# Layer 1's experts: the narrow chunk's guard with two-tensor operations, the last expert's additions on VectorE, and the first expert's rows loaded in two pieces

## What was changed

- The guard's step 1 of the narrow chunk: three operations of VectorE with two constants each (`tensor_scalar`) become three that take one constant from a column in SBUF, broadcast over the chunk as a second tensor (`scalar_tensor_tensor`). The wide chunks keep the operations that they had.
- The additions of `rows_rest` to the last expert's three chunks go from GpSimd to VectorE, which makes each behind the chunk's guard; GpSimd waits for them and sends. For that GpSimd's last pair of experts comes out of the loop.
- The rows of the first expert come in two loads: 512 of them, then the other 768. TensorE starts on the first 512 when their load is in. Behind the first up unit it turns the second chunk, and behind the fourth the third chunk; before, both turns came behind the fourth.
- A semaphore that nobody waits for is dropped.

```diff
--- before.py
+++ after.py
@@ -122,7 +122,7 @@
     gam = sb("gamma", [P, 1])
     bet = sb("beta", [P, 1])
     alp = sb("alpha", [P, 1])
-    eps = sb("eps", [P, 3])
+    eps = sb("eps", [P, 6])
     nought = sb("nought", [P, 1])
     bn = sb("batch_norm", [P, 16])
     gw0 = sb("gate0", [P, E])
...
@@ -324,6 +324,7 @@
         "rows_ok")
     carried, fill_ok, base_out = sems("pool_carried", "fill_ok", "base_out")
     scat = sems("rows_scattered_even", "rows_scattered_odd")
+    rA_first, added_ok = sems("rows_norm_first_in", "rest_added_by_dve")
     rA_in, rB_in, v_in, out_ok = (sems(f"{n}_even", f"{n}_odd") for n in ("rows_norm_in", "rows_rest_in", "l1_w_in", "out_ok"))
     b1_ok, ut_ok, uH_ok, uL_ok = sems("l1_biases_ok", "slots_transposed", "slots_hi_ok", "slots_lo_ok")
     up1, relu1, hi1, lo1, down1 = sems("up1_ok", "relu1_ok", "hi1_ok", "lo1_ok", "down1_ok")
@@ -596,8 +597,10 @@
             for q in range(2):
                 sp.wait_ge(wsp_out[q], 16 * (E + E))
             sv = slots.rearrange("(e t p) r -> e p t r", e=E, p=P)
+            sp.dma_start(rA[0][:, 0:TPB], sv[0, :, 0:TPB, 0:C]).then_inc(rA_first, 16)
             for q in range(2):
-                sp.dma_start(rA[q][:], sv[q, :, :, 0:C]).then_inc(rA_in[q], 16)
+                t = slice(TPB * (1 - q), ST)
+                sp.dma_start(rA[q][:, t], sv[q, :, t, 0:C]).then_inc(rA_in[q], 16)
                 for i in range(GR):
                     t = slice(TPB * i, TPB * i + WIDTH[i] // P)
                     sp.dma_start(rB[q][:, t], sv[q, :, t, C:ROW]).then_inc(rB_in[q], 16)
@@ -729,16 +732,19 @@
 
             pool.wait_ge(base_out, 16 * NS * NB)
 
-            def send(j, first):
+            def send(j, first, last=False):
                 sent = [0, 0]
                 for k in range(TB1):
                     q, k0, w, p = k // GR, k % GR * TPB, WIDTH[k % GR] // P, k % 2
-                    pool.wait_ge(z_ok, TB1 * j + k + 1)
-                    if not first or k >= 2:
-                        pool.wait_ge(out_ok[p], j * (16 * SENT[p]) + 16 * sent[p])
-                    nc.gpsimd.tensor_tensor(zo[:, p, 0:w], z2[:, p, 0:w], rB[q][:, k0:k0 + w, 0:C],
-                                            ALU.add).then_inc(zo_ok, 1)
-                    pool.wait_ge(zo_ok, TB1 * j + k + 1)
+                    if not last or k < GR:
+                        pool.wait_ge(z_ok, TB1 * j + k + 1)
+                        if not first or k >= 2:
+                            pool.wait_ge(out_ok[p], j * (16 * SENT[p]) + 16 * sent[p])
+                        nc.gpsimd.tensor_tensor(zo[:, p, 0:w], z2[:, p, 0:w], rB[q][:, k0:k0 + w, 0:C],
+                                                ALU.add).then_inc(zo_ok, 1)
+                        pool.wait_ge(zo_ok, TB1 * j + k + 1)
+                    else:
+                        pool.wait_ge(added_ok, k - GR + 1)
                     carry_pool(pool, TB1 * j + k)
                     for t in range(w):
                         nc.gpsimd.indirect_dma_start(
@@ -749,8 +755,9 @@
                     sent[p] += w
 
             send(0, True)
-            with pool.Fori(1, E // 2) as j:
+            with pool.Fori(1, E // 2 - 1) as j:
                 send(j, False)
+            send(E // 2 - 1, False, last=True)
 
 
         @block.scalar
@@ -1054,6 +1061,8 @@
                 nc.vector.memset(ones[:], 1.0)
                 nc.vector.memset(mean_of[:], 1.0 / C)
                 nc.vector.memset(carry[:], 0.0).then_inc(slot_ok, 1)
+                for i, v in enumerate((-BIG, BIG, 0.0)):
+                    nc.vector.memset(eps[:, 3 + i:4 + i], v)
                 ch(nc.vector.memset(scanm[:], 1.0))
                 nc.vector.memset(scanm[:, :, 0:1], 0.0)
                 dve.wait_ge(iotas, 10 + 3 * NS)
...
@@ -1510,6 +1519,21 @@
                     dve.wait_ge(down1, n - 3)
                 tt(h1L[:, i, 0:w], h1[:, i, 0:w], part(h1H[:, i, 0:w]), ALU.subtract).then_inc(lo1, 1)
 
+            def z2_free(n):
+                if isinstance(n, int) and n == GR * E - 1:
+                    dve.wait_ge(added_ok, 1)
+                else:
+                    dve.wait_ge(zo_ok, n - 1)
+
+            def bound(i, w):
+                return eps[:, 3 + i:4 + i].unsqueeze(2).to_broadcast([P, w, C])
+
+            def add_rest(n, k):
+                q, k0, w, p = k // GR, k % GR * TPB, WIDTH[k % GR] // P, k % 2
+                dve.wait_ge(z_ok, n + 1)
+                dve.wait_ge(out_ok[p], (E // 2 - 1) * (16 * SENT[p]) + 16 * sum(WIDTH[m % GR] // P for m in range(p, k, 2)))
+                tt(zo[:, p, 0:w], z2[:, p, 0:w], rB[q][:, k0:k0 + w, 0:C], ALU.add).then_inc(added_ok, 1)
+
             def guard(step, n, turn, k, first):
 
 
@@ -1522,12 +1546,19 @@
                     dve.wait_ge(rB_in[q], 16 * GR * turn + 16 * GR)
                     tt(a, ps[:, 7, 0:w * P].rearrange("p (t c) -> p t c", c=C),
                        rB[q][:, k0:k0 + w, C:C + 1].to_broadcast([P, w, C]), ALU.mult).then_inc(z1_ok, 1)
+                elif step == 1 and w < TPB:
+                    dve.wait_ge(z1_ok, n + 1)
+                    stt(z4[:, 0:w], a, 0.0, bound(0, w), ALU.is_lt, ALU.mult)
+                    stt(z3[:, 0:w], a, 0.0, bound(2, w), ALU.mult, ALU.is_equal)
+                    if not first:
+                        z2_free(n)
+                    stt(z2[:, p, 0:w], a, 0.0, bound(1, w), ALU.is_gt, ALU.mult).then_inc(zs_ok, 1)
                 elif step == 1:
                     dve.wait_ge(z1_ok, n + 1)
                     ts(z4[:, 0:w], a, 0.0, -BIG, ALU.is_lt, ALU.mult)
                     ts(z3[:, 0:w], a, 0.0, 0.0, ALU.mult, ALU.is_equal)
                     if not first:
-                        dve.wait_ge(zo_ok, n - 1)
+                        z2_free(n)
                     ts(z2[:, p, 0:w], a, 0.0, BIG, ALU.is_gt, ALU.mult).then_inc(zs_ok, 1)
                 elif step == 2:
                     dve.wait_ge(zs_ok, n + 1)
@@ -1548,6 +1579,8 @@
                     step, back = (0, 1) if f == FC1 - 1 else (f + 1, 2)
                     if not first or k >= back:
                         guard(step, TB1 * j + k - back, j if k >= back else j - 1, (k - back) % TB1, first and k - back < 2)
+                        if last and step == 3 and k - back >= GR:
+                            add_rest(TB1 * j + k - back, k - back)
                     if not (last and q):
                         if v == 5:
                             biases(2 * j + q + 1, 1 - q, first and q == 0)
@@ -1563,8 +1596,10 @@
             rest1(EU1 * E - 1, 3, WIDTH[-1], False)
             for step in range(1, 4):
                 guard(step, GR * E - 2, E // 2 - 1, TB1 - 2, False)
+            add_rest(GR * E - 2, TB1 - 2)
             for step in range(4):
                 guard(step, GR * E - 1, E // 2 - 1, TB1 - 1, False)
+            add_rest(GR * E - 1, TB1 - 1)
 
 
         @block.tensor
@@ -1776,8 +1811,11 @@
             ranks(NB - 1)
 
 
-            def slots_t(e, turn, q, k):
-                pe.wait_ge(rA_in[q], 16 * turn + 16)
+            def slots_t(e, turn, q, k, leading=False):
+                if leading:
+                    pe.wait_ge(rA_first, 16)
+                else:
+                    pe.wait_ge(rA_in[q], 16 * turn + 16)
                 pe.wait_ge(uL_ok, GR * e + k)
                 transposes(6, lambda t: rA[q][:, TPB * k + t, :], WIDTH[k] // P, ut_ok)
 
@@ -1821,11 +1859,12 @@
                     if f == 1 and (not first or k):
                         turn_y1(TB1 * j + k - 1, (k - 1) % TB1)
 
-            slots_t(0, 0, 0, 0)
-            for u in range(LAG):
+            slots_t(0, 0, 0, 0, leading=True)
+            up1_(0, 0, True)
+            slots_t(0, 0, 0, 1)
+            for u in range(1, LAG):
                 up1_(0, u, True)
-            for k in range(1, GR):
-                slots_t(0, 0, 0, k)
+            slots_t(0, 0, 0, 2)
             experts1(0, first=True)
             with pe.Fori(1, E // 2 - 1) as j:
                 experts1(j)
```

More of the change, by code:

```diff
@@ L301, in build @@
     ext_ok, ext_out = sems("tile_extras_ok", "tile_extras_out")
-    rt_ch, rt_max, rt_exp, sel0_ok, rank0_ok, cw_ok, pos_ok, tab_ok, posy_ok = sems(
+    rt_ch, rt_max, rt_exp, sel0_ok, rank0_ok, cw_ok, pos_ok, tab_ok = sems(
         "route0_chain", "route0_max", "route0_exp", "route0_chosen", "route0_ranks", "route0_weights", "slots0_ok",
-        "tile_table_ok", "y_rows_of_tokens_ok")
+        "tile_table_ok")
     slots_filled = nc.alloc_semaphore("slots_filled")
@@ L1264, in y_rows @@
                 stt(posy[:, h].rearrange("p k b g -> p k (b g)"), flat, float(h * (TH * N - HROWS)), tacc0[:],
-                    ALU.add, ALU.add).then_inc(posy_ok, 1)
+                    ALU.add, ALU.add)
             def x1(b):
```

## The program it belongs to

```python
def _L1_ffn_ref(h, gate_w, gate_b, w1, b1, w2, b2):
    C = max(1, math.ceil(CAPACITY_FACTOR * T / E))          # 1280 rows for each of 8 experts
    ...
    buf = jnp.zeros((E, C, D), dtype=h.dtype).at[idx, pos_safe].set(x, mode='drop')
    hmid = jax.nn.relu(jnp.einsum('ecd,edf->ecf', buf, w1) + b1[:, None, :])
    ybuf = jnp.einsum('ecf,efd->ecd', hmid, w2) + b2[:, None, :]
    y_tok = ybuf[idx, pos_g] * (prb * kept)[:, None]
    y = jnp.nan_to_num(y_tok.reshape(B, L, D), nan=0.0, posinf=10000.0, neginf=-10000.0)
    return y
...
t = t + _L1_ffn_ref(_ln_t(t), ...)
```

## The kernel as it stood

| | before |
|---|---|
| median of 3 runs | 790.16 us (789.07 to 791.59) |
| the profiled execution's own time | 792.95 us |
| its span in the profile | 791.1 us |
| mean granted TensorE clock | 0.852 of full speed |
| busy share of the span | TensorE 71%, VectorE 71%, ScalarE 66%, GpSimd 62% |
| the chain that ended last | TensorE 30%, GpSimd 19%, VectorE 15%, issue 15% |

### One profiled run, no edit

The page is one execution under the profiler, slowest core; times in us unless marked ns, Lnnn a source line. Parts: engine busy times, 40 slices in busy tenths (PEclk is TensorE's granted clock), DMA queues, the critical chain, the costliest instruction groups (busy, mean ns, idle before and its releaser), DMA issues.

```text
span 791.1 us, 12155 instructions
## 1 busy us (share of the span) xinstructions
PE 564.7 (71%) x2809; PEld 451.1 (57%) x2809; DVE 563.6 (71%) x1705; ACT 524.4 (66%) x931; POOL 487.9 (62%) x504
## 2 busy tenths in 40 slices
PE   0369945534459999999977988738803999999960
PEld 0257735433447777887755766627602777777750
DVE  4765528999958776777984899838820788888890
ACT  7947626756558888999975767717610877777740
POOL 5510211777777772177777776777772177777774
PEclk9979975555579999999997998978955999999985
DMA  9966789957159999899953575427835134555410
GB/s 206 200 135 161 195 241 304 325 140 248 58 162 305 367 357 346 275 319 326 317 194 90 181 260 171 152 94 240 266 93 151 34 107 133 163 150 148 124 38 6
DMA packets 123590, 153.90 MB, mean 195 GB/s; under 512 B 16340, under 2 KB 91451, under 8 KB 122384
## 3 DMA queue, kind: packets, MB, share of 16 engines
q1 hardware_dynamic: 109520, 125.44, 54.4%
q0 software_dynamic: 13824, 27.87, 10.9%
q10 hardware_dynamic: 192, 0.02, 0.0%
HBM read 80.42 MB, written 70.42 MB: 191 GB/s over the span
## 4 chain that ended last, share of the span: by engine, by line
PE 30%; POOL 19%; DVE 15%; issue 15%; SPq 8%; DMA 6%; ACT 5%; POOLq 1%; DVEq 0%; ACTq 0%
POOL rows_back L696 9%; PE banks L1574 8%; PE banks L1575 6%; PE banks L1576 6%; POOL l_rows_scratch L683 6%; PE banks L1580 5%; SPq L424 4%; POOL slots_scratch L712 3%; DMA tile_rows<-l_rows_scratch 3%; DVE l_hidden_lo L1511 2%; PE banks L1717 2%; DVE l_z_neg L1527 2%; DMA edge_lo<-x_lo 1%; DVE ln_stats L1079 1%; ACT x_norm L791 1%
## 5 line engine op out<-in xcount | busy, mean ns | idle before, releaser
L696 POOL DMA_INDIRECT rows_back<-l_y_scratch,y_rows_of_tokens x128 | 138.6, 1083 | 73.5 <-issue 44.0
L683 POOL DMA_INDIRECT l_rows_scratch<-rows,slots x128 | 129.4, 1011 | 63.5 <-issue 63.5
L744 POOL DMA_INDIRECT out_x<-l_out,rows_rest x80 | 85.7, 1071 | 27.3 <-issue 27.3
L861 ACT ACTIVATE hidden<-banks,tile_w 128x512 f32<-128x512 f32 x92 | 63.2, 689 | 21.2 <-PE banks L1576 11.8
L712 POOL DMA_INDIRECT slots_scratch<-rows_out,slot x64 | 63.7, 995 | 19.5 <-issue 18.6
L1717 PE MATMUL banks<-image_hi,conv_w_sign 128*128 128x512 f32 x144 | 65.9, 458 | 1.5 <-DVE image_lo L1401 1.5
L1305 DVE TENSOR_TENSOR tile_x_lo<-banks,tile_x_hi 128x512 fp32r<-128x512 f32 x46 | 31.8, 691 | 45.4 <-ACT tile_x_hi L852 45.3
L1717 PE MATMUL banks<-image_lo,conv_w_sign 128*128 128x512 f32 x144 | 63.8, 443 | 0.0
L1511 DVE TENSOR_TENSOR l_hidden_lo<-l_hidden,l_hidden_hi 128x512 fp32r<-128x512 f32 (+1 forms) x96 | 59.8, 623 | 5.5 <-ACT l_hidden_hi L1003 5.4
L1021 ACT ACTIVATE l_hidden<-banks,l_biases 128x512 f32<-128x512 f32 (+1 forms) x96 | 59.7, 622 | 4.9 <-PE banks L1576 4.3
L1328 DVE TENSOR_TENSOR hidden_lo<-hidden,hidden_hi 128x512 fp32r<-128x512 f32 x92 | 59.6, 689 | 0.0
(11 more groups left out here) (273 smaller groups left out, 1833.8 us busy)
## 6 DMA issues: line engine op xcount, KB each, us to landing
tile_w<-l_weights_scratch SPq DMA_DIRECT2D x46, 518.0 KB, 5.4
tile_rows<-l_rows_scratch SPq DMA_DIRECT2D x46, 272.0 KB, 4.5
l_y_scratch<-y_rows SPq DMA_DIRECT2D x46, 256.0 KB, 5.2
slots_scratch<-empty_row SPq DMA_DIRECT2D x8, 1290.0 KB
l_weights_scratch<-l_w_split SPq DMA_DIRECT2D x16, 512.0 KB, 5.0
l_w_parts<-l_weights_scratch SPq DMA_DIRECT2D x8, 1024.0 KB, 6.8
rows_norm<-slots_scratch SPq DMA_DIRECT2D x8, 640.0 KB, 4.5
conv_w_raw<-in_L_conv_weight SPq DMA_DIRECT2D x4, 1152.0 KB, 16.4
```

The costliest lines, as they stand in the source:

```text
L683: nc.gpsimd.indirect_dma_start(out=xs, out_offset=bass.IndirectOffsetOnAxis(ap=pos[:, k, b, g:g + 1], axis=0), in_=rowb[:, b, g, :], in_of ...
L696: nc.gpsimd.indirect_dma_start(out=back[:, b % HALF, k, g, :], out_offset=None, in_=ys[0:(h + 1) * TH * N, :], in_offset=bass.IndirectOffs ...
L744: nc.gpsimd.indirect_dma_start(out=out_rows, out_offset=bass.IndirectOffsetOnAxis(ap=rB[q][:, k0 + t, C + 1:C + 2].bitcast(U32), axis=0), ...
L861: nc.scalar.activation(hb[:, 2 * q + f, :], ps[:, 2 * q + f, :], ACT.Gelu, bias=part(W[r][:, 2 * F0 + f:2 * F0 + f + 1])).then_inc(gelu_ok, 1)
```

## Timing with the edit

The edit saved 0.7% of the run time.

The kernel took 784.23 us (median of 6 runs, 781.65 to 789.00) beside 789.61 us for the kernel before, measured with it. The ratio is 0.993, with a 95% interval of 0.9913 to 0.9947: faster by about 5.5 us (4.2 to 6.9).

A forecast was written before the change was run, and what follows sets the result against it. TensorE and VectorE pace each other in steady state, GpSimd just behind; in the last expert GpSimd alone sets the end. Start -2.0, end -3.1 and guard +1.0 sum to -4.1 us: 786.0 us, range 781.0 to 788.8.

The forecast's parts named there:

- the three signs: Experts at the kernel's end: start faster by 2.0 us, end faster by 3.1 us, guard slower by 1 us.
- the start: First expert's load and TensorE's second chunk turn: 1.2 us off the load, about 0.8 us off ScalarE's wait, -2.0 us.
- the end: Last expert: GpSimd's additions of 1.19, 1.21 and 0.71 us between its sends all leave the path, -3.1 us.
- the guard: Narrow chunk's guard on VectorE: the wait stays, three operations each last about 0.14 us longer, partly offset; +1 us.
- the load: Start of the experts: with 256 KB ahead instead of 640 KB, an estimated 1.2 us off TensorE's 4.48 us wait.
- the earlier turn of the second chunk: Start of the experts: a turn no longer behind four up units takes about 0.8 us off ScalarE's wait.
- two tensors in SBUF are held up by GpSimd's addition just as the old form was: Narrow chunk's guard: the new form's first operation still waits for GpSimd's wide addition, so no gain there.
- the first might slip in ahead of the addition: Narrow chunk's guard: this partly offsets the longer operations, leaving about 0.1 us for each of eight experts.
- operations that run free: Narrow chunk's guard: operations not held up beside GpSimd's addition would save about 1 us for each expert, giving 780 us.

## Review

### Why the prediction was right in its direction and its sum, and wrong in the size of each term

The change moves the last stage of the kernel, the experts, in four places, and in traces those places add up: the first load -1.5 us, TensorE's order at the start -1.4, the last additions -3.9, the guard +2.0, together -4.8 us. The stage measured 190.88 us before and 186.08 after, -4.80. The measured time fell from 789.61 to 784.23 us (ratio 0.993, interval 0.9913 to 0.9947). The prediction was 786.0 us, within 781.0 to 788.8, and it had the three signs right. That its sum came so near is in part luck: the start and the end gave 1.0 and 0.8 us more than forecast, the guard cost 1.0 us more, and these misses partly cancel, so that the sum missed the stage's -4.80 us by only 0.7.

**The main cause is the end.** In the last expert GpSimd alone sets the time: it sends ten blocks of rows one after another, and before the change its additions of 1.19, 1.21 and 0.71 us stood between them, with no wait for another engine behind 747.1 us. The prediction took those 3.1 us off, as VectorE would have each sum ready ahead of the send. With the additions moved alone, the stretch from VectorE's first operation on the last expert's hidden layer to the end went from 41.60 to 37.68 us, -3.92 us, and the kernel measured 0.9948 of before (0.9922 to 0.9973). The mechanism was right, the term too small: with an addition GpSimd's gap between two chunks' sends was 2.01, 2.02 and 1.52 us, of which the addition's own row is 1.19, 1.21 and 0.71. Without it the gaps were 0.63, 0.39 and 0.39 us, 4.14 us less in all, so on average about 0.3 us of each gap (a third of 4.14 - 3.11) was hand-off around the addition and went with it.

**The start** was given 1.2 us for the load and 0.8 for the earlier turn of the second chunk; it measured 1.5 and 1.4, the load's share as the remainder, as no run changed the load alone. The wait for the first rows fell from 4.48 us (640 KB) to 2.96 (256 KB). With TensorE's order changed alone the start shrank by 1.44 us: the second turn then follows 4.03 us behind the first instead of 7.17, and with it ScalarE's and VectorE's work on that chunk, for which their later units had stood waiting. The prediction counted only part of that.

**The guard** is where one step failed. The prediction held that two tensors in SBUF are held up by GpSimd's addition just as the old form was, since one subtraction of two such tensors had taken 1.47 us beside an addition. That was right: the first operation took 1.74 to 1.86 us beside the addition (old form 1.60 to 1.72), and with the guard changed alone the kernel was slower, 1.003 of before (1.0011 to 1.0048). With the guard changed and that addition cut to a quarter the same operation fell to 0.68 us in most experts and an expert's period from about 19.8 to 19.0 us, so the addition is the cause. But the prediction set off part of the longer operations because the first might slip in ahead of the addition, and so charged about 0.1 us for each of eight experts, 0.8 us, put as 1.0. In none of the seven experts where the two met did the first operation escape: it ended 0.3 us behind the addition's end. Each of the three operations ran about 0.13 us longer, 0.4 us together, of which an expert's period grew by 0.27 us; what took up the rest no run shows. Six periods make 1.61 us. The last stretch adds 0.42, and there it lies in GpSimd's row: the four sends between its additions to the last two chunks of the expert before the last took 4.53 us with the guard changed alone, where they had taken 4.11. That is +2.0 us where +1.0 was forecast. The price that the prediction named for operations that run free, 780 us, doesn't follow from its own terms either: 2.0 + 3.1 and about 1 us for each of eight experts off 790.16 us give about 777.

The Trainium skill, page SBUF — State Buffer, section Who interferes with whom, says that VectorE and GpSimd share one pair of ports to SBUF, and that a VectorE instruction with two inputs in SBUF contends with a GpSimd instruction that reads SBUF. By that rule the new form can't escape the addition, and the traces agree: 1.85 us beside it, 0.42 us without it. The same section says that a VectorE instruction with at most one SBUF input, outside the two-port modes, doesn't contend with GpSimd. The traces agree here too: the scaling of a chunk, with one input in PSUM and one in SBUF, took 0.69 us beside an addition, as it did where none ran (751.70 us in the same timeline). The timeline after, the addition and then the scaling:

```profile
739.12 1.26 POOL L743 TENSOR_TENSOR l_out<-l_z_guarded,rows_rest 128x512 f32<-128x512 f32 x1 [1.35 <-DVE l_z_guarded L1569]
...
739.67 0.69 DVE L1547 TENSOR_TENSOR l_z<-banks,rows_rest 128x512 f32<-128x512 f32 x1 [0.34 <-PE banks L1615]
```

What paid was work and waits taken off the engine that the stage stood on, at the start and at the end. Together they gave 1.55 + 1.44 + 3.92 = 6.9 us, and the guard gave 2.0 us of that back.

### What to carry to other kernels

When an engine sets the end alone, count the gap between its useful instructions and not the row of the one that you move: here 3.1 us of additions took 4.1 us of gaps with them. Before an operation is rewritten so that it escapes another engine, look in the trace for an operation of the new kind that met that engine; one row, a subtraction of two tensors that took 1.47 us beside an addition, told that the new form would be held up too. And read a small change by the stretch that it touches: where an edit didn't act, the loop and the last stretch repeated within 0.1 us from run to run, while the whole time of one kernel spread over 7 us. The start did not repeat so well: in one run it was 1.1 us longer with nothing changed there.

### What the runs showed of the hardware

- An operation whose second input is a column of one element for each partition, broadcast over the chunk, ran like one of two full tensors: 0.41 us on 128 x 256 elements, where a two-tensor operation of that size took 0.42 and the form with constants 0.28. Beside GpSimd's addition it was held up like a subtraction of two full tensors, to 1.85 us.
- The order in which the records start doesn't tell who is held up. With the guard changed alone VectorE's operation starts 0.33 us ahead of the addition in its record (675.23 against 675.56 us), and it is the one that waits, to 0.30 us behind the addition's end. The Trainium skill, page SBUF — State Buffer, section Who interferes with whom, says that issue order and not the shape of the operation decides who blocks. By the starts of the records VectorE would then have gone first, which isn't so here. That record starts 0.07 us ahead of the end of the operation before it on VectorE (674.59 + 0.71 = 675.30 us), so its start need not be when the operation had its way free; what decided it no run shows.
- Beside a short addition both engines lost time. With the addition cut to a quarter, VectorE's first operation took 0.68 us (0.42 alone), the addition 0.65 (0.48 in another expert of the same run), and VectorE's second operation 0.68 (0.41 alone).
